# A mixture of experts on one core: the order of the first gathers, the second rank's weights, the residual loads and the last output pieces

### What does this kernel compute?

```python
# x: (8, 512, 256) f32, taken as N = 4096 tokens of D = 256; E = 8 experts, F = 1024, two choices for each token
z = rotate_and_gate(x)                 # linear, folded by the kernel into W_in
t = z @ W_in + b_in                    # (N, 256)
probs = softmax(t @ W_gate + b_gate)   # (N, 8)
topv, topi = top_k(probs, 2); topv = topv / sum(topv)
route = zeros(N, E).at[n, topi].set(topv)
mid = relu(einsum('nd,edh->neh', t, W1) + b1)        # W1: (8, 256, 1024)
eout = einsum('neh,ehd->ned', mid, W2) + b2          # W2: (8, 1024, 256)
moe_out = einsum('ne,ned->nd', route, eout)
out = x + moe_out @ W_out + b_out
```

### What was edited?

- GpSimd gathers tile 1 before it computes the first table, not after.
- For the second rank alone, squares, norms, powers, table and the four pieces are done one tile later (`phase`: tiles 1, 2 and 3 of the first group, not 0, 1 and 2). Other ranks keep their tiles.
- The residual x is loaded in 16 pieces of 256 KB, two in each of the tiles 28 to 35, instead of four pieces of 1 MB in tile 27.
- The first `y_by_choice` load of the last stage is in two halves; the last output step is multiplied, added and stored in two halves, each with a bank of its own, and the last three stores are issued by SyncE, not GpSimd.

```diff
@@ -55,6 +55,7 @@
         YB = [bank[i] for i in (4, 5)]
         LB = [bank[i] for i in (6, 7)]
         LASTB = [bank[i] for i in (4, 3)]
+        ENDB = [bank[i] for i in (3, 4)]
         NB4 = bank[4]
         TB = [bank[i] for i in (2, 3)]
         ZB = [bank[i] for i in (0, 1, 4, 5)]
@@ -287,6 +288,7 @@
         s_sc = [sem(f"rows_scattered{i}") for i in range(2)]
 
         s_yi = [sem(f"pairs_loaded{i}") for i in range(NS)]
+        s_y0 = [sem(f"first_pairs_loaded{t}") for t in range(CT)]
         s_y1 = sem("first_choice_scaled")
         s_z = sem("choices_mixed")
         s_zp = sem("mix_transposed")
@@ -294,8 +296,8 @@
         s_op = sem("out_product")
         s_xb = sem("x_plus_bias")
         s_o = sem("out_ready")
-        s_xf = [sem(f"residual_loaded{i}") for i in range(4)]
-        s_st = sem("out_stored")
+        s_xf = [sem(f"residual_loaded{i}") for i in range(NS // 2)]
+        s_st, s_st2 = sem("out_stored"), sem("last_out_stored")
 
         block = ctx.enter_context(nc.Block())
 
@@ -334,6 +336,11 @@
                 step(i, i % 2)
 
         XB0 = 30
+
+        def phase(a):
+
+            return a % GT - (1 if a < GT else 0)
+
 
         def load_channels(eng, half):
 
@@ -380,13 +387,13 @@
                     sp.dma_start(xsr[:, a % 2, :, h * P:(h + 1) * P], gx[:, a % 2, h, :], transpose=True
                                  ).then_inc(s_xd[a % 2], 16)
 
-            def load_residual():
-
-                sp.wait_ge(s_wl, 4 * E)
-                sp.wait_ge(s_yp, N // TS + 1)
-                for c in range(4):
-                    sp.dma_start(xres[c].rearrange("p (t d) -> p t d", t=XC), x_t[:, c * XC:(c + 1) * XC, :]
-                                 ).then_inc(s_xf[c], 16)
+            def load_residual(q):
+
+                if q == 0:
+                    sp.wait_ge(s_wl, 4 * E)
+                    sp.wait_ge(s_yp, N // TS + 1)
+                for i in range(2 * q, 2 * q + 2):
+                    sp.dma_start(residual(i), x_t[:, i * CT:(i + 1) * CT, :]).then_inc(s_xf[q], 16)
 
             def store_z(i):
                 sp.wait_ge(s_zlo, i + 1)
@@ -412,15 +419,24 @@
                     load_w1(j)
                 if a % GT == 2 and j < E:
                     load_w2(j)
-                if a == XB0 - 3:
-                    load_residual()
+                if 0 <= a - (XB0 - 2) < NS // 2:
+                    load_residual(a - (XB0 - 2))
 
             sp.wait_ge(s_sc[0], 16 * H * ((NTILE + 1) // 2))
             sp.wait_ge(s_sc[1], 16 * H * (NTILE // 2))
 
-            for i in range(NS):
+            for t in range(CT):
+                sp.dma_start(pairs(0)[:, t:t + 1], y_t[:, t:t + 1]).then_inc(s_y0[t], 16)
+            for i in range(1, NS):
                 sp.dma_start(pairs(i), y_t[:, i * CT:(i + 1) * CT]).then_inc(s_yi[i], 16)
-            sp.wait_ge(s_st, 16 * NS)
+            sp.wait_ge(s_o, NS - 1)
+            sp.dma_start(out_t[:, (NS - 2) * CT:(NS - 1) * CT, :], residual(NS - 2)).then_inc(s_st2, 16)
+            for t in range(CT):
+                sp.wait_ge(s_o, NS + t)
+                sp.dma_start(out_t[:, (NS - 1) * CT + t:(NS - 1) * CT + t + 1, :], residual(NS - 1)[:, t:t + 1]
+                             ).then_inc(s_st2, 16)
+            sp.wait_ge(s_st2, 16 * 3)
+            sp.wait_ge(s_st, 16 * (NS - 2))
 
         @block.gpsimd
         def _(pool):
@@ -510,9 +526,9 @@
             for q in range(4):
                 pool.wait_ge(s_zst[q], 16 * (NT // 8))
             gather(0)
+            gather(1)
             pool.wait_ge(s_ho, 1)
             table(0)
-            gather(1)
             for a in range(NTILE):
                 if a + 2 < NTILE:
                     if a == 0:
@@ -520,13 +536,13 @@
                     else:
                         pool.wait_ge(s_xd[a % 2], 16 * H * ((a + 1) // 2))
                     gather(a + 2)
-                if a % GT == 2 and a // GT + 1 < E:
+                if phase(a) == 2 and a // GT + 1 < E:
                     table(a // GT + 1)
                 if a:
                     scatter(a - 1)
             scatter(NTILE - 1)
 
-            for i in range(NS):
+            for i in range(NS - 2):
                 pool.wait_ge(s_o, i + 1)
                 pool.dma_start(out_t[:, i * CT:(i + 1) * CT, :], residual(i)).then_inc(s_st, 16)
 
@@ -640,12 +656,12 @@
                                          scale=cbits[:, 0, 1, bass.ds(r, 1)].bitcast(f32))
                     m.then_inc(s_mf, 1)
                 if j + 1 < E:
-                    if a % GT == 0:
+                    if phase(a) == 0:
                         w1_squares(j + 1)
                         w2_squares(j + 1)
-                    if 0 < a % GT < 3:
+                    if 0 < phase(a) < 3:
                         for i in range(2):
-                            piece(j + 1, 2 * (a % GT - 1) + i)
+                            piece(j + 1, 2 * (phase(a) - 1) + i)
 
             for a in range(NTILE):
                 tile(a, a % 2, a // GT)
@@ -657,11 +673,14 @@
                 s.activation(zt[:, par].rearrange("p t k c -> p (t k c)"), bank[par][:], ACT.Copy).then_inc(s_zt, 1)
 
             def scale_first(i, par):
-                act.wait_ge(s_yi[i], 16)
+                if i:
+                    act.wait_ge(s_yi[i], 16)
                 act.wait_ge(s_rte, 1)
                 if i >= 2:
                     act.wait_ge(s_z, (i - 1) * CT)
                 for t in range(CT):
+                    if i == 0:
+                        act.wait_ge(s_y0[t], 16)
                     s.activation(y1r[:, par, t, :], pairs(i)[:, t, 0, :], ACT.Copy,
                                  scale=route[:, 0, i * CT + t:i * CT + t + 1]).then_inc(s_y1, 1)
                 if i >= 1:
@@ -963,11 +982,11 @@
                     dve.wait_ge(s_mh, a * 4 + (b + 1))
                     v.tensor_tensor(mids[:, par, 1, b, :], midf[:, b, :], mids[:, par, 0, b, :],
                                     ALU.subtract).then_inc(s_mq, 1)
-                    if b == 2 and a % GT == 1 and j + 1 < E:
+                    if b == 2 and phase(a) == 1 and j + 1 < E:
                         powers(j + 1, XB[0][:, 0:2])
-                if 0 < a % GT < 3 and j + 1 < E:
+                if 0 < phase(a) < 3 and j + 1 < E:
                     for i in range(2):
-                        piece(j + 1, 2 * (a % GT - 1) + i)
+                        piece(j + 1, 2 * (phase(a) - 1) + i)
                 if a:
                     y_out(a - 1, 1 - par)
                 else:
@@ -975,9 +994,7 @@
 
             def add_bias(i):
 
-                c, q = divmod(i, NS // 4)
-                if q == 0:
-                    dve.wait_ge(s_xf[c], 16)
+                dve.wait_ge(s_xf[i // 2], 16 * 2)
                 v.tensor_tensor(residual(i), residual(i), bc(boutb[:].unsqueeze(1), [P, CT, D]), ALU.add
                                 ).then_inc(s_xb, 1)
 
@@ -1021,7 +1038,11 @@
 
             combine(mix)
             finish(NS - 2, 0)
-            finish(NS - 1, 1)
+            dve.wait_ge(s_xb, NS)
+            for t in range(CT):
+                dve.wait_ge(s_op, NS + t)
+                v.tensor_tensor(residual(NS - 1)[:, t], ENDB[t][:, 0:D], residual(NS - 1)[:, t], ALU.add
+                                ).then_inc(s_o, 1)
 
         @block.tensor
         def _(pe):
@@ -1219,10 +1240,11 @@
                 if t == 0 and (not isinstance(a, int) or g < E):
                     pe.wait_ge(s_wl, g * 4 + 4)
                 split = not isinstance(a, int) or g + 1 < E
-                first_layer(a, par, e, g * (GT // 2) + (t + 1) // 2, g + 1 if t == 1 and split else None)
+                ph = phase(a) if isinstance(a, int) else t
+                first_layer(a, par, e, g * (GT // 2) + (t + 1) // 2, g + 1 if ph == 1 and split else None)
                 if later(a, 1):
                     last = expert(a - 1)
-                    if t == 2 and split:
+                    if ph == 2 and split:
                         pe.wait_ge(s_s, g + 2)
                     second_layer(a - 1, 1 - par, last)
 
@@ -1259,7 +1281,13 @@
                     project(i - 1, 1 - par)
 
             combine(mix_t)
-            project(NS - 1, (NS - 1) % 2)
+            pe.wait_ge(s_zt, NS)
+            pe.wait_ge(s_o, NS - 2)
+            for t in range(CT):
+                for k in range(KD):
+                    last = mm(ENDB[t][:, 0:D], zt[:, (NS - 1) % 2, t, k, :], wout[:, k, :], start=(k == 0),
+                              stop=(k == KD - 1))
+                last.then_inc(s_op, 1)
 
 
 # ---- launch: one core; inputs and outputs as the reference has them ----
```

### Where does the old version spend its time?

The page is one execution under the profiler, slowest core; times in us unless marked ns, Lnnn a source line. Parts: engine busy times, 40 slices in busy tenths (PEclk is TensorE's granted clock), DMA queues, the critical chain, the costliest instruction groups (busy, mean ns, idle before and its releaser), DMA issues.

```text
span 573.9 us, 13848 instructions
## 1 busy us (share of the span) xinstructions
PE 524.4 (91%) x4337; PEld 451.2 (79%) x4338; DVE 347.2 (60%) x696; ACT 280.2 (49%) x499; POOL 226.4 (39%) x288
## 2 busy tenths in 40 slices
PE   7889946799999999999999999999979999994995
PEld 6656634588888888888888888888858888883884
DVE  3769895266485495495485575584535666651662
ACT  2434954454664564664664753664323443421661
POOL 4300016145446446446356366356223433312222
PEclk7999987699999999999999999999989999998999
DMA  7307334545446335345246256224942223304972
GB/s 214 128 2 231 114 117 136 120 137 150 84 138 166 84 120 163 92 130 169 76 129 174 73 147 158 78 61 101 327 92 56 76 75 74 76 19 149 395 280 93
DMA packets 81704, 74.68 MB, mean 130 GB/s; under 512 B 47287, under 2 KB 69500, under 8 KB 81660
## 3 DMA queue, kind: packets, MB, share of 16 engines
q1 hardware_dynamic: 71568, 49.43, 30.0%
q0 software_dynamic: 8768, 24.65, 14.3%
q10 hardware_dynamic: 1324, 0.05, 0.2%
HBM read 45.53 MB, written 18.61 MB: 112 GB/s over the span
## 4 chain that ended last, share of the span: by engine, by line
PE 77%; DMA 8%; DVE 5%; issue 3%; SPq 2%; POOL 2%; ACT 1%; POOLq 0%; ACTq 0%; DVEq 0%
PE bank L1208 33%; PE bank L1178 11%; PE bank L1179 11%; PE bank L1180 11%; PE bank L1245 5%; DMA z_by_token<-w1s 2%; DMA region<-z_by_token,src 2%; DVE w1s L803 2%; DMA region<-region 1%; SPq L380 1%; PE bank L1255 1%; DMA b2b<-in_L_ffn_b 1%; DMA w1s<-in_x 1%; PE bank L1194 1%; PE bank L1043 1%
## 5 line engine op out<-in xcount | busy, mean ns | idle before, releaser
L638 ACT ACTIVATE region<-bank,b1p,cbits 128x256 f32<-128x256 f32 x312 | 158.0, 560 | 200.5 <-PE bank L1180 172.6
L1208 PE MATMUL bank<-w2s,region 128*128 x1824 | 205.7, 273 | 0.6 <-issue 0.6
L1208 PEld LDWEIGHTS bank<-w2s,region 128*128 128x128 f16 x1824 | 178.0, 98 | 22.7 <-issue 1.9
L1178 PE MATMUL bank<-region,w1s 128*128 128x256 f16 x624 | 173.9, 279 | 9.4 <-DMA region<-region 8.2
L1179 PE MATMUL bank<-region,w1s 128*128 128x256 f16 x624 | 173.8, 279 | 0.0
L1180 PE MATMUL bank<-region,w1s 128*128 128x256 f16 x624 | 173.6, 278 | 0.0
L506 POOL DMA_INDIRECT y_by_choice<-region,dst x78 | 84.0, 1077 | 203.8 <-DVE region L952 189.4
L962 DVE CAST region<-region 128x512 f16<-128x512 f32 x156 | 68.8, 441 | 120.8 <-ACT region L638 88.9
L498 POOL DMA_INDIRECT region<-z_by_token,src x78 | 80.6, 1034 | 89.7 <-DMA z_by_token<-w1s 62.5
L964 DVE TENSOR_TENSOR region<-region 128x512 f16<-128x512 f32 x156 | 108.7, 697 | 5.4
L1178 PEld LDWEIGHTS bank<-region,w1s 128*128 x624 | 62.8, 101 | 19.0 <-issue 10.5
(11 more groups left out here) (236 smaller groups left out, 371.9 us busy)
## 6 DMA issues: line engine op xcount, KB each, us to landing
region<-in_L_ffn_W SPq DMA_DIRECT2D x16, 1024.0 KB
w1s<-y_by_choice SPq DMA_DIRECT2D x14, 512.0 KB, 10.4
w1s<-in_x SPq DMA_DIRECT2D x8, 512.0 KB, 8.8
z_by_token<-w1s SPq DMA_DIRECT2D x16, 256.0 KB, 2.6
region<-in_x SPq DMA_DIRECT2D x2, 1024.0 KB, 6.4
out<-region POOLq DMA_DIRECT2D x8, 256.0 KB, 5.8
region<-z_by_token,src POOLq DMA_INDIRECT x78, 3.0
y_by_choice<-region,dst POOLq DMA_INDIRECT x78
```

The lines of the kernel that those rows point to most:

```text
L638: m = s.activation(midf[:, b, c * TS:(c + 1) * TS], FB[b][:, c * TS:(c + 1) * TS], ACT.Relu, bias=b1p[:, bass.ds(r, 1), f:f + 1].rearrange ...
L1178: mm(o, w, xs[:, par, 0, k, :], start=(k == 0), stop=False)
L1208: last = mm(YB[par][:, h * D:(h + 1) * D], mids[:, par, l, b, c * TS + h * P:c * TS + (h + 1) * P], w2_at(e, w, f), start=(f == 0 and l == ...
```

### How fast was the old version?

| | |
|---|---|
| time, median of 3 runs | 575.68 us (572.63 to 577.54) |
| profiled execution: its time, its span | 575.7 us, 573.9 us |
| PE (TensorE matmul) busy | 524.4 us, 91% |
| DVE (VectorE) busy | 347.2 us, 60% |
| ACT (ScalarE) busy | 280.2 us, 49% |
| POOL (GpSimd) busy | 226.4 us, 39% |
| HBM traffic | 112 GB/s over the span |
| mean granted TensorE clock | 0.965 |

### Did it help?

Change in run time: -3.1%.

| | before | after |
|---|---|---|
| time, median of 10 runs | 576.07 us (572.63 to 577.54) | 558.12 us (554.77 to 560.37) |
| ratio, with its 95% interval | | 0.969 (0.9665 to 0.9716) |
| span of the profiled execution | 573.9 us | 558.0 us |
| mean granted TensorE clock | 0.965 | 0.972 |

A forecast was written before the change was run, and what follows sets the result against it. TensorE, working 91% of the span, was taken to bound the kernel. Terms 12.0 + 6.3 + 2.0 = 20.3 us gave 555.4 us if all is won; with 2.5 us taken off, 558 us, range 554 to 565.

The forecast's parts named there:

- The three gaps: TensorE's idle waits at 100, 108 and 420 us (3.69, 3.84 and 4.46 us) would go: 12.0 us.
- The low clock behind them: After each gap TensorE runs partly at 1.2 instead of 2.4 GHz; estimated loss 1.7 + 2.9 + 1.7 = 6.3 us.
- The allowance of 2.5 us: Taken off the gain: first table 2 us later, gather sharing DMA engines, second rank's weights tight for tile 4.
- The ends of the last stage, 2.0 us: Start and end of the last stage: 0.7 us from an earlier start, 1.3 us from a shorter end.
- Half a first load: At the last stage's start, it should let the mixing start some 0.7 us earlier.
- the last add and the stores from SyncE: At the last stage's end, an add of half the width and a store off GpSimd save about 1.3 us.

### Why was the prediction right, and where its terms were not?

558 us was forecast and 558.12 us measured.

- **The three gaps.** That 12.0 us of TensorE's waiting would go (3.69 us for the turned rows of tile 1, 3.84 us for the squares of the second rank's W2, 4.46 us for turned rows behind the residual) was right: all of it is gone in the profile of the kernel after, and with the low clock behind it, it is the main cause of the gain. With the gather ahead of the first table alone the kernel won 7.0 us; with the second rank's weights a tile later alone it won 4.9 us; with the residual x spread over eight tiles alone it won 5.9 us; with the two edits of the last stage alone 2.0 us. Added, these are 19.8 us, for 17.9 us (16.4 to 19.3) with all of them. The two gaps among the first tiles were separate: the gather alone left the wait for the squares, at 3.0 us for 3.8. The first of the three is not closed in every execution: in two more traces with the whole or nearly the whole change 2.3 and 1.5 us of it were back.
- **The low clock behind them.** An estimate of 6.3 us was made from the granted clock of three stretches. The lead over the kernel before is 12.25 us at the second layer of tile 0, for 7.5 us of idle time, and the residual's place gave 6.30 us for 4.46 us: so 4.7 and 1.8 us, 6.5 us in all. The estimate held, and it is a third of what the gaps cost.
- **The allowance of 2.5 us.** This was taken off for a later first table, a gather that shares the DMA engines with a weight load, and weight pieces that end close to when tile 4 needs them. 3.4 us were lost between tile 0 and tile 28. The third came true: the last piece of the second rank's weights was ready 1.0 us after tile 4 wanted it (1.1 to 1.8 us in three more traces). The second did not show in this execution, but fits the two others, where the 1 MB load was issued while the last gather instruction of tile 1 ran, and TensorE waited 2.3 and 1.5 us. The first didn't come true: the first table ended 0.7 us later, not 2 us, since its second operation took 0.31 us in place of 2.34. The rest, some 2.2 us net, went in steps of under a microsecond at about every fourth tile, most of them put down to no other engine. Those "issue" waits before first-layer matmuls were 2.7, 2.1, 1.6 and 1.5 us in the four traces with all parts that act on the gaps, and 0.3 to 0.9 us in the kernel before and in those with one part alone. In the kernel after all five stand right behind the branch that ends a round of the loop over groups of four tiles (branch at 213.54 us, next matmul at 215.02 us, of which 0.65 us idle). The kernel before has the same branches and no such wait at them; why some branches cost one was not found.
- **The ends of the last stage, 2.0 us.** In the traces the two ends together won 0.4 us, and by the times of these edits alone 2.0 us (0.6 to 3.3). The sum was near, but both terms were mis-sized. Half a first load was to let the mixing start some 0.7 us earlier, and to win that much. The first half held: ScalarE got its data 0.84 us sooner, and TensorE's first transposes began as much sooner. The second half failed, because TensorE's steady work is gated by the second step's pairs. Those landed 6.3 us after their issue in place of 4.6 us, and the clock stayed at 1.2 GHz for 9.6 us from the first transposes in place of 3.5 us; the stage's start lost 3.7 us. With the first load whole again the 4.6 us came back, the start of the stage took 2.3 us less, and the time was 557.1 us beside 561.2 us on the same chip. In the other direction, the last add and the stores from SyncE were put at 1.3 us and gave 4.1 us. The missing term was GpSimd: where the last store is GpSimd's, the span ends 5.4 us after that store's issue has ended, and 3.6 us after it landed, because GpSimd's closing instruction runs until 0.2 us before the end. With two more stores moved off GpSimd that instruction ended 3.5 us before the span, and from TensorE's last product to the end it took 2.6 us in place of 3.1.

So the main terms were right, and the nearness to a tenth of a microsecond was luck. Of the last stage's terms one was 4.4 us too high and the other 2.8 us too low, and 3.4 us were lost where 2.5 were set aside. These did not quite cancel: the account from the traces makes 15.9 us where 17.8 us were forecast, and the rest of the agreement is the spread between executions (554.8 to 560.4 us). On another chip the same kernel took 561.16 us, for 577.39 us before.

### What carries over to other kernels?

A gap on the engine that bounds the kernel costs its idle time and can cost a stretch at the low clock after it, as all three did here; both can be read from the rows, and here they added up to within a microsecond. Where one DMA queue carries both big loads and small transfers that gate each tile, spread the load in pieces over tiles and put each piece behind the tile's own transfers. Splitting the first of a series of loads helps only if the first one is what the steady state waits for: follow the chain of waits to see which transfer it goes through. And look at what each engine still does after its last transfer, since the end of this program waited for all of them.

### What did the runs show of the hardware?

- **The clock after a gap.** After TensorE was idle for 3.69, 3.84 and 4.46 us the granted clock fell to 1.2 GHz, as it did after 2.28, 2.98, 3.21 and 3.5 to 4.6 us in the other traces. After 1.0, 1.5 and 1.8 us it stayed at 1.00. But after a gap of 2.85 us it stayed at 1.00 too, so a gap of two to three microseconds sometimes cost nothing more than itself. After the 2.28 us gap the matmuls ran at 0.11 us each for the first nine and only then at 0.21 us. The Trainium skill, TensorE: Matmul & The Clock Gate, section "Wait — 56ns, not 53.3ns?", gives start to start as the columns over 1.2 GHz, or over 2.4 GHz plus 2.5 ns; for 256 columns that is 213 and 109 ns, and the traces agree with 0.21 and 0.11 us.
- **A load in halves slows the next one.** With two transfers of 256 KB ahead of those of 512 KB, the next one landed 5.7 to 6.4 us after its issue (three traces); with the first one whole, 4.5 to 4.6 us (six traces). All transfers together moved 226, 228 and 272 GB/s in the first 7.3 us from the first issue in halves, and 276 to 301 GB/s in 7.2 us with the first whole; so in one of the three the rate was nearly the same and the next load still came 1.1 us late. How the transfers interfere was not tested.
- **GpSimd's end.** In the eight traces where GpSimd issues the last output store or all but the last three, the end of the span stands at a fixed distance from its last one: 5.4 us (four traces) or 5.2 us (four) from the end of its issue to the end of the span. GpSimd's last store of 256 KB landed 2.5 us after its issue began, and SyncE's stores of that size at the end landed in 2.2 us. (While the loads of the stage ran, GpSimd's took some 6 us.) The Trainium skill, DMA: Bandwidth & Descriptors, section "Latency and other measured facts", puts the first byte at about 1 us for GpSimd's path and 0.6 us for SyncE's; the 0.4 us between the stores here agree with that. What lies between the landing and the end is GpSimd's closing `DRAIN`: 5.7 to 5.9 us long in these traces, from the issue of its last store to 0.2 us before the end. What it waits for is not shown.
- **A table's second operation.** The first table's `tensor_scalar` on one column took 2.34 us in four kernels, where it followed the gather of tile 0, and 0.30 or 0.31 us in the five where it followed the gather of tile 1. The operations behind it took the same. In the two of the five where the load of W1 was issued during the last gather instruction, that instruction took 2.0 us in place of 0.95 us. The cause of neither is known.
